# One block for the dense layer, the second attention and the gated layer, with the work at their seams and at the start reordered

### What is the reference?

```python
# x: 16 sequences of 256 rows of 512; all in float32
x = x + attn(_ln(x) * (scale1 + 1.0) + shift1) * gamma1      # 16 heads of 32, q and k normalised
h = _gelu_tanh((_ln(x) * (scale2 + 1.0) + shift2) @ Wfc1.T + bfc1)   # 512 -> 2048
x = x + (h @ Wfc2.T + bfc2) * gamma2
...
h = ada_rms(x, time_emb, ln1_w, ln1_tw)                      # second layer
q, k, v = h @ Wq.T, h @ Wk.T, h @ Wv.T                       # 8 query heads, 1 key head of 64, rotary
x = x + softmax(q k / 8) v @ Wo.T
h = ada_rms(x, time_emb, ln2_w, ln2_tw)
return x + silu(h @ Wg.T) * (h @ Wu.T) @ Wd.T                # 512 -> 2048 -> 512
```

### Which lines change?

- **One block.** `mlp_l0`, `attention_l1` and `mlp_l1` are written into a single block; the meeting of the engines and the clearing of semaphores between the first two of them are gone. The waits for weight pieces now use 24 shared semaphores in turn (`Arrivals`) instead of one for each piece. The second attention's output weights and rotary tables get fixed places, and are loaded by the dense layer's SyncE program.
- **First seam.** The dense layer's first two hidden chunks (`hidden`, 12 matmuls each) are issued by TensorE at the end of the first attention's block. The dense layer then begins at its third chunk; its first activations stand one step earlier, and the rounding of the streamed weight pieces one step later.
- **Second seam.** In the last block of rows of the dense layer, the second attention's root mean squares come ahead of the first bias addition, its transposes come ahead of the last row tile's sums, and two residuals move behind its low parts.
- **Start.** In the first attention's opening the first two weight pieces are rounded ahead of the modulation, the fold of the first section comes ahead of the second section's product, the rotary angles are made later, and VectorE's and GpSimd's statistics of the second batch move ahead.

`dense.hidden` holds the same loop as the lines removed from `up`. The diff below is cut, and changes of indentation alone are left out. Line numbers are those of the kernel before and after.

```diff
@@ -714,9 +744,9 @@
                     first, second = At(0, 0), At(0, 1)
                     layer_norm(first, 0)
                     layer_norm(first, 1)
-                    norms(first, 0)
                     layer_norm(second, 0)
                     layer_norm(second, 1)
+                    norms(first, 0)
                     norms(first, 1)
                     make_unit(first, 1)
                     even(first, 0)
@@ -796,19 +826,18 @@
 
                 def opening():
                     first, second = At(0, 0), At(0, 1)
+                    for n in range(2):
+                        weights.round(act, n)
                     for pair in range(2):
                         modulate(first, pair)
-                        weights.round(act, pair)
-                    weights.round(act, 2)
-                    weights.round(act, 3)
+                    for n in range(2, 6):
+                        weights.round(act, n)
                     act.wait_ge(const_ready, 2)
                     act.activation(sm[:, 0:H0], sm[:, 0:H0], ACT.Exp).then_inc(const_ready, 1)
                     take_k(first, 0)
                     squares(first, 0)
-                    weights.round(act, 4)
                     take_k(first, 1)
                     squares(first, 1)
-                    weights.round(act, 5)
                     modulate(second, 0)
                     modulate(second, 1)
                     weights.round(act, 6)
@@ -1116,11 +1145,11 @@
                 def opening():
                     first, second = At(0, 0), At(0, 1)
                     section_product(0)
-                    section_product(1)
                     pe.wait_ge(early_loaded, 64)
+                    section_fold(0)
+                    section_product(1)
                     transposes_h(first, 0)
                     transposes_h(first, 1)
-                    section_fold(0)
                     section_fold(1)
                     project_q(first, 0)
                     project_k(first, 0)
@@ -1140,6 +1169,11 @@
 
                 opening()
                 over_batches(body, first=0)
+                pe.wait_ge(y_bias, B * TB)
+                pe.wait_ge(pT_ready[15 % G], B * NG)
+                pe.wait_ge(oTl_ready, B * NG)
+                for j in range(2):
+                    dense.hidden(pe, psF[2 + j], At(0, 0), j)
 
             @block.vector
             def _(dve):
@@ -1316,25 +1350,25 @@
                     for t in range(TB):
                         layer_norm(first, t)
                         normalise(first, t)
-                    take_rows(1)
-                    angles()
                     dve.wait_ge(early_loaded, 64)
                     by_feature(0)
+                    take_rows(1)
+                    for n in range(2):
+                        weights.rest(dve, n)
                     by_feature(1)
                     for pair in range(2):
                         low_h(first, pair)
-                        weights.rest(dve, pair)
                     weights.rest(dve, 2)
                     weights.rest(dve, 3)
                     limit_scales()
                     take_q(first, 0)
-                    square_sums(first, 0)
-                    take_q(first, 1)
-                    weights.rest(dve, 4)
                     layer_norm(second, 0)
+                    weights.rest(dve, 4)
                     layer_norm(second, 1)
-                    square_sums(first, 1)
                     weights.rest(dve, 5)
+                    square_sums(first, 0)
+                    take_q(first, 1)
+                    square_sums(first, 1)
                     normalise(second, 0)
                     normalise(second, 1)
                     take_v(first, 0)
@@ -1344,6 +1378,7 @@
                     take_v(first, 1)
                     low_h(second, 0)
                     inverses(first, 1)
+                    angles()
                     low_h(second, 1)
                     weights.rest(dve, 6)
                     take_rows(2)
...
@@ -233,6 +245,16 @@
             last = pe.transpose(ps[:, t * P:(t + 1) * P], self.xn[:, t, c * P:(c + 1) * P], ident[:, :])
         last.then_inc(self.hT_ready, 1)
 
+    def hidden(self, pe, ps, b, j):
+        parts = self.up.parts("p (j k n) -> p j k n", j=self.NJ, k=CC)
+        if b.first():
+            self.weights.wait_for(pe, "up", j)
+        for k in range(CC):
+            if j == 0:
+                pe.wait_ge(self.hl_ready, b.count(CC, k + 1))
+            last = split_products(pe, ps[:, :], [w[:, j, k, :] for w in parts], (self.hh[:, k, :], self.hl[:, k, :]), k == 0, k == CC - 1)
+        last.then_inc(self.up_ready, 1)
+
     def modulate(self, act, ps, b, c):
         act.wait_ge(self.hT_ready, b.count(CC, c + 1))
         wait(act, self.hl_ready, b.count(CC, c - 1))
...
@@ -278,14 +300,18 @@
         self.h32 = tile("h32", [P, CC, L])
         self.hh = tile("hh", [P, CC, L], F32R)
         self.hl = tile("hl", [P, CC, L], F32R)
+        self.out = SplitTile(nc, None, "a1_out", CC, C, at)
+        at += 8 * CC * C
+        self.rope = tile("rope", [P, 2, TB, 2, D1 // 2])
         self.end = at
+        self.rope_loaded = [sem(f"rope_loaded{i}") for i in range(2)]
         self.half_ready = sem("half")
         self.x_loaded = [sem(f"x_loaded{i}") for i in range(2)]
         self.stats_ready, self.mean_ready, self.square_ready, self.var_ready = sem("stats"), sem("mean"), sem("square"), sem("var")
         self.rstd_ready, self.xn_ready = sem("rstd"), sem("xn")
         self.hT_ready, self.h32_ready, self.hh_ready, self.hl_ready = sem("hT"), sem("h32"), sem("hh"), sem("hl")
         order = [("qkv", 0, 2), ("qkv", 2, 4), ("qkv", 4, 6), ("qkv", 6, 8), ("out", 0, 2), ("out", 2, 4)]
-        self.weights = ChunkWeights(sem, "w", {"qkv": self.qkv}, {"qkv": io["Wqkv1T"], "out": io["WoT"]}, order)
+        self.weights = ChunkWeights(sem, "w", {"qkv": self.qkv, "out": self.out}, {"qkv": io["Wqkv1T"], "out": io["WoT"]}, order, arrivals)
 
     def load(self, sp, x, b, row=None):
         wait(sp, self.xn_ready, (b - 2).count(TB, TB))
...
@@ -1542,7 +1577,8 @@
         TAKEN = 4
         NEXT_AT = {6: 0, 7: 1, 8: 2, 9: 3}
         EARLY = 3
-        PIECES_AT = {0: (3, 4, 5), 1: (6, 7), 2: (8, 9), 3: (10, 11), 4: (12, 13), 5: (14, 15)}
+        HIDDEN, GELU_AT = 2, {0: 0, 1: 1, 2: 2, 3: None}
+        PIECES_AT = {1: (3, 4), 2: (5,), 3: (6, 7), 4: (8, 9), 5: (10, 11), 6: (12, 13), 7: (14, 15)}
 
         STATS_AT, ROOT_AT, NORM_AT = {4: 0, 5: 1, 6: 2, 7: 3}, {8: 0}, {8: 0, 9: 1, 10: 2, 11: 3}
         HT_AT = {12: 0, 13: 1, 14: 2, 15: 3}
@@ -1551,11 +1587,13 @@
         def chunk(b, s, lag):
             return (b, s - lag) if s >= lag else (b - 1, NJ + s - lag)
 
+        def gelu_chunk(b, s):
+            return (b, GELU_AT[s]) if b.first() and s in GELU_AT else chunk(b, s, ACT_LAG)
+
         def pieces(b, s, fn, table):
             if s in table and b.live(NB):
                 fn(b, table[s])
 
-        with nc.Block() as block:
             @block.sync
             def _(sp):
 
@@ -1600,6 +1638,8 @@
                         sp.wait_ge(stored[t], 16)
                     for i in range(2):
                         attend.load(sp, scratch["x2"], At(0, i))
+                for i in range(2):
+                    attend.load_rope(sp, scratch, At(0, i))
 
                 def body(b):
                     if b.value() == NB:
@@ -1607,6 +1647,8 @@
                     if b.value() == NB:
                         for t in range(TT):
                             back(b - 1, t)
+                    for n in range(TAKEN, len(attend.weights.order)):
+                        attend.weights.load(sp, n)
                         for t in range(TT):
                             store(b - 1, t)
                     elif (b - 1).live(NB):
@@ -1651,8 +1693,8 @@
                     for s in range(NJ):
                         if b.value() == NB and s == 0:
                             attend.root(pool, At(0, 0), 0)
-                            scale(b - 1, 0)
                             attend.root(pool, At(0, 0), 1)
+                        scale(b - 1, 0)
                             add(b - 1, 0)
                             residual(b - 1, 1)
                         if s == OUT_AT and (b - 1).live(NB) and b.value() < NB:
@@ -1707,15 +1749,8 @@
                     dense.transposes(pe, psT[c % 2], ident, b, c)
 
                 def up(b, j):
-                    if b.first():
-                        weights.wait_for(pe, "up", j)
                     wait(pe, act_ready, b.count(NJ, j - 1))
-                    for k in range(CC):
-                        if j == 0:
-                            pe.wait_ge(hl_ready, b.count(CC, k + 1))
-                        last = split_products(pe, psU[j % 2][:, :], [w[:, j, k, :] for w in W1],
-                                              (hh[:, k, :], hl[:, k, :]), k == 0, k == CC - 1)
```

(125 more changed lines are left out.)

379 lines of the change are left out of this document (177 added, 202 removed).

### What did one profiled run look like?

How to read it: one execution, slowest core, us unless ns; L and a number is a source line. 1 busy time by engine, 2 the same in 40 slices (tenths; PEclk the granted TensorE clock), 3 DMA queues, 4 the chain that set the end, 5 groups by cost and what they waited for, 6 DMA issues and landing times.

```text
span 3006.7 us, 45440 instructions
## 1 busy us (share of the span) xinstructions
PE 2911.0 (97%) x16020; PEld 2343.8 (78%) x16020; DVE 1355.0 (45%) x3644; ACT 1310.9 (44%) x3273; POOL 883.1 (29%) x743
## 2 busy tenths in 40 slices
PE   6899999997999999999899999999999999999999
PEld 4677777774788888888677777788888888888887
DVE  6777777774422222222366666543333332222222
ACT  4787777775433333233266666532222232111111
POOL 3788888884011101111155555300000000000000
PEclk8999999998999999999999999999999999999999
DMA  3011111013311101111201221331111141211111
GB/s 144 26 50 50 51 50 49 31 54 139 119 50 50 40 10 50 49 50 39 88 27 63 67 67 49 120 109 56 56 57 56 67 147 53 70 42 43 43 42 43
DMA packets 90816, 185.39 MB, mean 62 GB/s; under 512 B 10272, under 2 KB 12960, under 8 KB 88160
## 3 DMA queue, kind: packets, MB, share of 16 engines
q1 hardware_dynamic: 86272, 176.08, 17.0%
q10 hardware_dynamic: 4320, 6.41, 0.7%
HBM read 131.01 MB, written 51.45 MB: 61 GB/s over the span
## 4 chain that ended last, share of the span: by engine, by line
PE 49%; DVE 1%; issue 0%; POOL 0%; ACT 0%; DVEq 0%
PE kept L97 10%; PE kept L99 10%; PE kept L98 10%; PE m_psD L99 4%; PE m_psD L97 4%; PE m_psD L98 4%; PE a_psS L2173 2%; PE kept L2194 2%; PE kept L2183 1%; PE a_psF L2183 1%; PE kept L2162 1%; PE a_psF L2194 0%; PE kept L2675 0%; PE kept L323 0%; DVE a_nmax L2323 0%
## 5 line engine op out<-in xcount | busy, mean ns | idle before, releaser
L97 PE MATMUL kept<-m_hh,m_up_high 128*128 128x512 f32 x1024 | 404.2, 395 | 14.5 <-PEq L54 6.6
L99 PE MATMUL kept<-m_hh,m_up_low 128*128 128x512 f32 x1024 | 399.8, 390 | 0.0
L98 PE MATMUL kept<-m_hl,m_up_high 128*128 128x512 f32 x1024 | 399.6, 390 | 0.0
L99 PE MATMUL m_psD<-m_down_high,m_ul 128*128 128x512 f32 x1024 | 398.5, 389 | 0.0
L97 PE MATMUL m_psD<-m_down_high,m_uh 128*128 128x512 f32 x1024 | 398.4, 389 | 0.0
L98 PE MATMUL m_psD<-m_down_low,m_uh 128*128 128x512 f32 x1024 | 398.3, 389 | 0.0
L2769 DVE TENSOR_TENSOR m_u<-kept,m_gate 128x512 f32<-128x512 f32 x128 | 88.5, 692 | 603.2 <-PE kept L99 603.2
L1672 ACT ACTIVATE m_act<-kept,m_b 128x512 f32<-128x512 f32 x128 | 88.1, 688 | 448.7 <-PE kept L99 448.7
L665 POOL TENSOR_TENSOR a_prob<-a_prob,a_rd 128x512 f32<-128x512 f32 x208 | 233.1, 1139 | 108.8 <-DVE a_rd L1288 107.8
L770 ACT ACTIVATE a_prob<-a_prob,a_nmax 128x256 f32<-128x256 f32 x512 | 253.2, 498 | 26.8 <-DVE a_nmax L1278 26.8
L1773 DVE TENSOR_TENSOR m_ul<-m_act,m_uh 128x512 fp32r<-128x512 f32 x128 | 100.8, 790 | 360.3 <-ACT m_uh L1675 360.3
(11 more groups left out here) (218 smaller groups left out, 5834.1 us busy)
## 6 DMA issues: line engine op xcount, KB each, us to landing
a_xin<-x SPq DMA_DIRECT2D x34, 512.0 KB, 4.7
a_xres<-x SPq DMA_DIRECT2D x64, 256.0 KB, 4.4
x<-a_y SPq DMA_DIRECT2D x64, 256.0 KB, 2.0
x<-m_y SPq DMA_DIRECT2D x64, 256.0 KB, 2.0
m_xres<-x SPq DMA_DIRECT2D x62, 256.0 KB, 5.3
m_xin<-x SPq DMA_DIRECT2D x60, 256.0 KB, 5.1
hidden<-m_h SPq DMA_DIRECT2D x8, 1024.0 KB, 5.0
x3h<-m_y SPq DMA_DIRECT2D x32, 256.0 KB, 2.2
```

The lines of the kernel that those rows point to most:

```text
L97: eng.matmul(out, stat[0], mov[0], start=first, stop=False)
L98: eng.matmul(out, stat[0], mov[1], start=False, stop=False)
L99: return eng.matmul(out, stat[1], mov[0], start=False, stop=last)
```

### How long did it take before?

| | before |
|---|---|
| median of 3 runs | 3014.1 us |
| lowest and highest | 3010.54 and 3016.83 us |
| the profiled execution, its time | 3008.62 us |
| its span | 3006.7 us |
| TensorE matmul busy | 2911.0 us, 97% |
| VectorE, ScalarE, GpSimd busy | 1355.0, 1310.9, 883.1 us |
| TensorE busy, 0 to 670 us | 635.43 of 670 us |
| TensorE busy, 670 to 780 us (first seam) | 87.52 of 110 us, granted clock 0.88 |
| TensorE busy, 780 to 1540 us (dense layer, second seam) | 736.78 of 760 us |
| TensorE busy, 2300 to 3006 us (gated layer) | 700.98 of 706 us |

### What happened to the run time?

The kernel now needs 0.71% less time.

The kernel became faster. Over four runs each the median went from 3012.55 to 2992.3 us; the ratio is 0.9929 with a 95% interval of 0.9915 to 0.9943. A second set of five runs gave 2992.75 us and a ratio of 0.9939 (0.9927 to 0.9951). The forecast was 2998 us with a range of 2990 to 3007.

The account below looks back on a forecast made before the run. The prediction took TensorE, busy 97% of the span, to bound the kernel. Gains of 7 + 7 + 2 = 16 us off 3014.1 gave 2998 us, with a range of 2990 to 3007.

Parts of the forecast that it names:

- The change removes no matmul, so only TensorE's idle time can be won: Whole kernel: TensorE is busy 97% of the span, so only its idle time at the three places touched can be won.
- The start, 2 us: First projection, waiting until 22.98 for a weight's low part, starts about 2.5 us earlier; later GpSimd waits may absorb some; 2 us.
- The seam ahead of the dense layer, 7 us: Two early chunks run in TensorE's first idle stretch; third chunk about 8 us earlier, weight stream may return 1 us; 7 us.
- the block's start: Dense layer's block: start kept at 748, as VectorE, the last stores and the meeting still hold it.
- The strongest way to end slower: Early chunks hold TensorE and the meeting beyond 748, streamed weights come no sooner, second attention's new stalls eat the other gain.
- The 3021 us: Whole kernel's time if early chunks hold the meeting and new stalls come; slower by over 0.2% had chance 0.04.
- The forecast's other step: Third hidden chunk waits only for a 1.28 us table load and about 0.7 us of work, starting near 750.5.
- The seam behind the dense layer, 7 us: Without the meeting, transposes under last sums, projections start 9 us earlier, near 1475; VectorE's residuals lose part; 7 us.

### Why was the prediction right, and where one term was too small?

The forecast was 2998 us, from gains of 7 us at the first seam, 7 us at the second and 2 us at the start. Measured were 2992.3 us, 20 us under the 3012.55 us of before, inside the range of 2990 to 3007. The main cause is that TensorE is held up less at three places. In the traces they are worth 7 to 9 us at the start, 4.9 or 7.7 us at the seam ahead of the dense layer, and 5.5 to 6 us at the seam behind it; 2.6 us are given back at the end. That the total lay within 6 us is partly luck: the start was priced 5 to 7 us too low, while the seam behind the dense layer was priced 1 to 1.5 us too high and the loss at the end not at all.

**The change removes no matmul, so only TensorE's idle time can be won: right in the main.** In the two profiles its busy time is 2911.0 us both times, and its idle time falls from 95.7 to 82.7 us. In one place, though, matmuls became shorter, since they no longer run at the half clock (1.7 us, in the value projections), and in another longer (the dense layer's first 24 matmuls, 8.5 us instead of 7.1). Put back alone, each part raised the median by 4.6 to 7.1 us: 2997.03 us with the start as before, 2999.44 us with the two hidden chunks back in the dense layer's block, 2997.86 us with the engines' meeting back, and 2997.37 us with the old order at that seam. The times alone, with 95% intervals of 3 to 5 us to a side, can't rank them.

**The start, 2 us: the term that was mis-sized.** I looked at the first projection only (22.98 to 20.06, 2.9 us) and feared that later waits would absorb some of it. The opposite happened. Before, the value projection waits another 2.17 us for the low part of its weights, and TensorE then runs its matmuls 0.43 us apart at the half clock; the granted clock was 0.63 from 40 to 44 us. The change makes these low parts earlier, and both are gone: 2.3 us in the starts of the matmuls on either side of the wait, and 1.7 us in the 18 matmuls behind it. With that part alone back, together with the second batch's statistics, the wait was 2.18 us, and from the first projection to the end of the first batch's output projection it took 120.2 us, against 116.1 us as the mean of five traces with the whole new start. With the whole start back, the last matmul of the first attention's output projection stood at 737.78 us, against 726.25 to 730.29 us (mean 729.03) in the five; at the end of the first batch the lead is 7.3 us, and the rest can be scatter. So the term is 7 to 9 us, not 2. Both waits stood in the view of waits before, as one row of 6.5 us with two times and a longest of 4.3, and I took only the longest.

**The seam ahead of the dense layer, 7 us: about right in size, with the block's start wrong.** The forecast let TensorE run the dense layer's first two chunks of hidden columns before the engines meet. The third hidden chunk stood 18.18 us behind the last fold (the small matmuls with which TensorE ends the first attention) before, and 13.29 us behind it in the first trace of the changed kernel. I had held the new block's start fixed, on the ground that the last stores and the meeting hold it anyway. In that trace it was not fixed: TensorE ran the two early chunks at the half clock (0.50 from 733 to 737 us), finished them last, and the block began 11.2 us behind the fold instead of 7.7. In a second profile of the same kernel the clock was 1.00 there, the block began 8.4 us behind the fold, and the third chunk 10.50 us. With the chunks put back into the dense layer's block the third was at 18.23 us again. So the gain is 4.9 us or 7.7 us, by the clock that the execution happens to have. The strongest way to end slower, that the early chunks hold the meeting, did happen, in all six traces with early chunks: the block began 1.3 us behind TensorE's last early matmul in each, which cost some 3.5 us in two and 0.7 us in four, of a gross gain of 8.4 us. The 3021 us named for that case came with no sum. The forecast's other step, that the third chunk then waits only for a table load and the first activation, held: it began 2.1 us behind the block's start, where it had begun 10.5 us behind it. Before, those 10.5 us were the two chunks and 3.17 us of waiting for an activation that stood behind the rounding of streamed weights; chunks and rounding were only put back together, so how the 8.4 us divide between them is not shown.

**The seam behind the dense layer, 7 us: nearly right in size, too simple in cause.** The second attention's projections now begin 2.3 us behind the dense layer's last sum instead of 11.7, and TensorE's wait there fell from 8.37 to 1.89 us. VectorE with its residuals took up the next statistics 3.65 us behind the first projection (1466.63 and 1462.98), and GpSimd's rotated rows were waited for 4.5 us instead of 3.4, so part was lost as forecast: from the dense layer's first sum to the second attention's first output matmuls 5.5 to 6 us are left (776.37 against 770.90 and 770.42). I had put this down to the missing meeting, with the transposes' place a detail. The runs show that each of the two needs the other. With the meeting back (without the clearing of semaphores) and the new order kept, TensorE waited 9.09 us and the stretch took 778.79 us. With one block and the old order, it waited 2.38 and 5.49 us for VectorE, and the stretch took 777.31 us. Either alone gives nothing: VectorE's additions and residuals, among which it forms the low part that TensorE waits for, fill the same time as the meeting.

**What was given back at the end.** From the first of the last four stores to the end of the span it took 8.3 us before and 10.9 us in both profiles of the changed kernel. The changed kernel clears the semaphores of all stages there, where the old one had cleared the dense layer's at the seam; that this is the reason is only argued: no run took it apart, and two other kernels with the same clearing had 9.8 us. The stretch from the second attention's first output matmuls to those stores varied from 1456.8 to 1461.5 us among the kernels, though no edit touched it; that is the size of the scatter between executions.

### What carries over to other kernels?

Sum all waits of the same kind in a stretch, and not only the longest: a second wait for a weight's low part, of 2.17 us, was worth about 4 us, since the matmuls behind it ran at half the clock. Where two things fill the same gap (here a meeting of the engines, and another engine's queue of work), taking away one can give nothing, as it did here; look at what each engine still has to do inside the gap before pricing either. Work that is pulled ahead of a meeting is free only while it ends before the meeting's last comer, so size it at the engine's slower clock as well; here 24 matmuls took 8.5 us at the lower clock (for the most part) and 5.7 us at the full one, and held the meeting at both.

### What did the runs show that was not expected?

- The same program runs the same 24 matmuls ahead of the meeting at either clock. In one profile they took from 733.42 to 741.93 us, at a granted clock of 0.50 and later 0.71; in another from 734.68 to 740.40 us at 1.00. TensorE's wait ahead of the last fold was 0.81 us in both; in the first the clock fell during that fold (0.75 from 732 to 733 us), and in the second it did not, though TensorE waited another 0.33 us behind the fold. What decided between them is not shown. This moved the next block's start by 2.8 us (11.2 against 8.4 us behind the fold). The Trainium skill, "TensorE: Matmul & The Clock Gate", section "What's actually happening", says that the number of matmuls at the low clock at a kernel's start varies from run to run of one kernel. This trace pair shows the same in the middle of a kernel, where the page doesn't speak of it.
- Matmuls of 512 columns start 0.43 us apart at 1.2 GHz (41.82 and 42.25 us) and 0.23 us apart at 2.4 GHz (36.39 and 36.61 us). The Trainium skill, "TensorE: Matmul & The Clock Gate", section "Wait — 56ns, not 53.3ns?", gives 426.7 and 215.7 ns; the first agrees, and the second is shorter than the 0.23 us measured here, which decides.
- Between executions of one kernel the device time spread over 2990.7 to 2995.5 us (four runs of the changed kernel), and over 3004.4 to 3017.6 us in 20 runs of the kernel before; a single profile against a single profile gave 13 us where the medians gave 20.
